# An embedding tower with two interaction layers: products three tiles wide, rotations by DMA, new engine orders

**Profile.** One profiled execution on the slowest core, in us unless ns is written; L12 is line 12 of the kernel. 1 busy time (PEld: TensorE's weight loads), 2 busy tenths in 40 slices (PEclk: granted clock), 3 DMA queues, 4 the chain that ended last, 5 costly groups with the idle time before them and its releaser, 6 DMA issues.

```text
span 2475.6 us, 38091 instructions
## 1 busy us (share of the span) xinstructions
PE 2289.5 (92%) x7880; PEld 1320.3 (53%) x7880; DVE 2393.4 (97%) x4057; ACT 1543.1 (62%) x2705; POOL 2118.0 (86%) x1676
## 2 busy tenths in 40 slices
PE   1999999999999999999999999999999999999998
PEld 0555555555555555555555555555555555555553
DVE  3999999999999999999999999999999999999995
ACT  1666666666666666666666666666666666666662
POOL 5999988998899988999889998999988998787782
PEclk9999999999999999999999999999999999999999
DMA  2000000000000000000000000000000000000000
GB/s 67 5 4 5 21 0 5 4 4 21 2 4 5 4 20 3 4 4 5 19 3 5 4 4 19 4 4 5 21 1 5 4 4 21 0 0 0 0 0 0
DMA packets 40292, 19.29 MB, mean 8 GB/s; under 512 B 34801, under 2 KB 35441, under 8 KB 40114
## 3 DMA queue, kind: packets, MB, share of 16 engines
q0 software_dynamic: 8192, 8.40, 1.7%
q1 hardware_dynamic: 32050, 10.45, 1.7%
HBM read 11.49 MB, written 0.00 MB: 5 GB/s over the span
## 4 chain that ended last, share of the span: by engine, by line
DVE 35%; PE 34%; issue 15%; POOL 11%; DVEq 3%; ACT 2%; POOLq 0%; DMA 0%; ACTq 0%
DVE raw L564 14%; PE acc L308 10%; POOL low L254 9%; DVE whole L543 9%; DVE xr L613 5%; PE misc L308 5%; PE acc L322 4%; PE acc L325 4%; PE acc L323 4%; DVE parts L537 3%; PE ybank L297 2%; ACT high L446 2%; DVE z L572 1%; PE ybank L414 1%; POOL emb L238 1%
## 5 line engine op out<-in xcount | busy, mean ns | idle before, releaser
L254 POOL TENSOR_TENSOR low<-raw,high 128x512 fp32r<-128x512 f32 x1408 | 1871.9, 1357 | 243.5 <-ACT high L446 227.5
L446 ACT CAST high<-raw 128x512 fp32r<-128x512 f32 x1408 | 852.0, 618 | 503.9 <-DVE raw L564 498.5
L564 DVE TENSOR_TENSOR raw<-ybank,xr 128x512 f32<-128x512 f32 x1408 | 899.9, 675 | 4.4 <-ACT xr L459 4.4
L322 PE MATMUL acc<-high,w2h 128*128 128x512 f32 x1408 | 795.4, 565 | 0.0
L308 PE MATMUL acc<-whole,w2t 128*128 128x512 f32 x1280 | 599.9, 599 | 0.0
L325 PE MATMUL acc<-low,w2h 128*128 128x512 f32 x1408 | 554.7, 394 | 0.8 <-POOL low L254 0.8
L323 PE MATMUL acc<-high,w2l 128*128 128x512 f32 x1408 | 553.2, 393 | 0.0
L308 PE MATMUL misc<-whole,w1t 128*128 128x512 f32 x1024 | 523.4, 613 | 9.2 <-DVE whole L543 3.0
L543 DVE TENSOR_TENSOR whole<-ybank,xr 128x512 f32<-128x512 f32 x640 | 411.7, 674 | 0.0
L543 DVE TENSOR_TENSOR whole<-ybank,bsb 128x512 f32<-128x512 f32 x512 | 340.1, 685 | 8.0
L308 PEld LDWEIGHTS acc<-whole,w2t 128*128 128x128 f32 x1280 | 233.1, 190 | 195.6 <-issue 153.5
(11 more groups left out here) (50 smaller groups left out, 1302.3 us busy)
## 6 DMA issues: line engine op xcount, KB each, us to landing
emb<-land SPq DMA_DIRECT2D x7, 1024.0 KB, 5.4
land<-in_tbl,idxs POOLq DMA_INDIRECT x224, 2.4
w2t<-in_W SPq DMA_DIRECT2D x1, 1024.0 KB, 6.2
emb<-in_tbl,idxs POOLq DMA_INDIRECT x32, 2.4
wt<-in_W_top SPq DMA_DIRECT2D x1, 512.0 KB, 6.1
w1t<-in_W1a SPq DMA_DIRECT2D x1, 320.0 KB, 3.7
whole<-in_W1b SPq DMA_DIRECT2D x1, 256.0 KB, 4.6
wt<-in_W_top SPq DMA_DIRECT2D x1, 256.0 KB, 5.7
```

Of the source, the lines that this page charges most:

```text
L254: nc.gpsimd.tensor_tensor(low[:, i % PART_RING, :], raw[:, i % RAW_RING, :], high[:, i % PART_RING, :].bitcast(F32), ALU.subtract)\
L322: nc.tensor.matmul(psum, w2h[:, k, :], high[:, slot, :], start=False, stop=False)
L446: nc.scalar.copy(high[:, i % PART_RING, :], raw[:, i % RAW_RING, :]).then_inc(s_high, 1)
L564: nc.vector.tensor_tensor(raw[:, k % RAW_RING, :], y, x, ALU.mult).then_inc(s_raw, 1)
```

**Old kernel.**

| what | value |
|---|---|
| time, median of 3 runs | 2477.14 us (2476.98 to 2478.33) |
| the profiled execution's own time | 2477.76 us |
| its span | 2475.6 us |
| VectorE (DVE) busy | 2393.4 us, 97% |
| TensorE (PE) busy | 2289.5 us, 92% |
| GpSimd (POOL) busy | 2118.0 us, 86% |
| ScalarE (ACT) busy | 1543.1 us, 62% |
| chain that ended last, shares | DVE 35%, PE 34%, issue 15%, POOL 11% |
| copy of a tile's landing buffer by DMA, 1024 KB, issue to landing, median | 5.4 us |
| granted TensorE clock, mean | 0.997 of full speed |

**Reference program.**

```python
def cin_layer(h, h0, W, b):                        # h: (B, Hn, 64), h0: (B, 32, 64)
    Wr = W.reshape(128, Hn, 32)
    return relu(einsum('bhd,bmd,ohm->bod', h, h0, Wr) + b[None, :, None])
e = stack([tbl_f[ids[:, f]] for f in range(32)], axis=1)      # (1024, 32, 64), f32
x1 = cin_layer(e, e, W1, b1)
x2 = cin_layer(x1[:, :64], e, W2, b2)
z = sum(concatenate([x1[:, 64:], x2], axis=1), axis=-1)       # (1024, 192)
h = concatenate([z, dense_ctx], axis=1)                       # (1024, 208)
h = relu(h @ W_top1 + b_top1); h = relu(h @ W_top2 + b_top2)
y = h @ W_top3
```

**Change tried.**

- The twelve rotated products of the second layer's split form are made in four groups of three tiles (1536 columns): one VectorE instruction with y broadcast over three rotations, one ScalarE cast, one GpSimd subtraction. Twelve are split now, and four are f32 (three of them made in one instruction).
- The rotations, by multiples of 16 rows, are made by six DMA transfers a chunk in place of three VectorE shuffles.
- The bf16 parts of the embedding are made per half tile, from and in the landing buffer; the copy of the landing buffer is gone, and GpSimd's gathers are issued in 12 of 16 chunks, after the parts of the tile before are read.
- The first layer's bias is a row of the extra tile p16, and its direct half is rectified and summed by one VectorE instruction.
- The sums over positions are kept per tile and reduced within the loop.
- The order of the work on all engines is new; 16 chunks are unrolled in the loop in place of 2.

The core of the diff:

```diff
-BETA = (31, 30, 16, 13)
-SPLITS = ((1, 0), (1, 1), (1, 2), (1, 3), (2, 1), (2, 2), (2, 3), (3, 1), (3, 2), (3, 3), (0, 3))
-RAW_RING = 11
-PART_RING = 11
-GATHER_IN = PER_TILE - 3
+TURN = 16
+EXTRAS = 24
+EXTRA_Y, EXTRA_B = slice(0, EXTRAS), slice(32, 32 + EXTRAS)
+WIDE = XS - 1
+GROUPS = 4
+SPLITS = YS * WIDE
+W1_3, W_L1, W_0 = 0, 3, 7
+ROT_DONE = 16 * 2 * WIDE
+HALF_D = D // 2
+GATHERS_IN = 12
...
+        raw = sb("raw", [P, GROUPS, WIDE, N])
+        high = sb("high", [P, GROUPS, WIDE, N], F32R)
+        low = sb("low", [P, GROUPS, WIDE, N], F32R)
+        z1 = sb("z1", [P, N])
+        z2 = sb("z2", [P, N])
...
+        def thrice(tile):
+            return tile.unsqueeze(1).to_broadcast([P, WIDE, N])
...
+            def rotate(c, parity):
+                sp.wait_ge(s_x, 2 * c + 2)
+                for a in range(1, XS):
+                    turn = a * TURN
+                    sp.dma_start(xr[0:P - turn, parity, a, :], xr[turn:P, parity, 0, :]).then_inc(s_rot, 16)
+                    sp.dma_start(xr[P - turn:P, parity, a, :], xr[0:turn, parity, 0, :]).then_inc(s_rot, 16)
+            with sp.Fori(0, CHUNKS, 2) as c:
+                rotate(c, 0)
+                rotate(c + 1, 1)
...
+            def low_part(c, k):
+                n = c * GROUPS + k
+                pool.wait_ge(s_high, n + 1)
+                nc.gpsimd.tensor_tensor(low[:, k, :, :], raw[:, k, :, :], high[:, k, :, :].bitcast(F32), ALU.subtract)\
+                  .then_inc(s_low, 1)
+            def iteration(c, g, t=None):
+                if t is not None and g == 0:
+                    next_rows(t + 1)
+                for k in range(GROUPS):
+                    if t is not None and g == 0 and k == GROUPS - 1:
+                        pool.wait_ge(s_parts, 2 * t + 3)
+                    low_part(c, k)
+                if t is None:
+                    return
+                for f in range(min(g, GATHERS_IN) * FIELDS // GATHERS_IN, min(g + 1, GATHERS_IN) * FIELDS // GATHERS_IN):
...
+        def pe_iteration(pe, c, g, t):
...
+            def use_split(of, k, last=False):
+                n = of * GROUPS + k
+                j = (k + 1) % YS
+                psum = acc2[:, (g + 1) % 2 if last else parity, :]
+                pe.wait_ge(s_high, n + 1)
+                for a in range(WIDE):
+                    nc.tensor.matmul(psum, w2h[:, j * WIDE + a, :], high[:, k, a, :], start=False, stop=False)
+                    nc.tensor.matmul(psum, w2l[:, j * WIDE + a, :], high[:, k, a, :], start=False, stop=False)
+                pe.wait_ge(s_low, n + 1)
+                for a in range(WIDE):
+                    done = nc.tensor.matmul(psum, w2h[:, j * WIDE + a, :], low[:, k, a, :], start=False,
+                                            stop=last and a == WIDE - 1)
+                done.then_inc(s_sused, 1)
+            if live(c):
+                pe.wait_ge(s_w123, c + 1)
+                if past(c - 1):
+                    pe.wait_ge(s_z2, c - 1)
+                for j in range(1, YS):
+                    nc.tensor.matmul(sum2, w2w[:, j, :], whole[:, W1_3 + j - 1, :], start=(j == 1), stop=False)
+            if live(c + 1):
+                if live(c):
+                    pe.wait_ge(s_raw, c * GROUPS + 1)
+                make_y(1, 1)
+            if live(c - 1):
+                use_split(c - 1, GROUPS - 1, last=True)
+            if live(c + 1):
+                use_l1(0)
+                if live(c):
+                    pe.wait_ge(s_raw, c * GROUPS + 2)
+                make_y(1, 2)
+                if live(c):
+                    pe.wait_ge(s_raw, c * GROUPS + 3)
+                make_y(1, 3)
+                pe.wait_ge(s_p16, c + 2)
+                nc.tensor.matmul(misc[:, :], w16[:, :], p16[:, :], start=False, stop=False)
+                use_l1(1)
+                use_l1(2)
+                use_l1(3)
+            if live(c):
+                use_split(c, 0)
...
+        def first_part(lo, hi):
+            nc.scalar.copy(parts[:, lo:hi, 0, :].rearrange("p d f -> p f d"), land_top[:, :, lo:hi, 1]).then_inc(s_first, 1)
+        def middle_part(act, lo, hi, piece):
+            act.wait_ge(s_rest, piece)
+            nc.scalar.copy(parts[:, lo:hi, 1, :].rearrange("p d f -> p f d"), land_top[:, :, lo:hi, 1]).then_inc(s_mid, 1)
+        def act_iteration(act, c, g, t):
+            def high_part(of, k):
+                n = of * GROUPS + k
+                act.wait_ge(s_raw, n + 1)
+                if past(n - (GROUPS - 1)):
+                    act.wait_ge(s_sused, n - (GROUPS - 1))
+                nc.scalar.copy(high[:, k, :, :], raw[:, k, :, :]).then_inc(s_high, 1)
+            if live(c + 1):
+                act.wait_ge(s_tp, c + 2)
+                nc.scalar.copy(stack[:, (g + 1) % 2, :], misc_b[0:PARTS * FIELDS, 0:N]).then_inc(s_stack, 1)
+            if live(c - 1):
+                high_part(c - 1, GROUPS - 1)
+            if live(c + 1):
+                act.wait_ge(s_bgen, c + 2)
+                nc.scalar.copy(bsb[:, (g + 1) % 2, :], misc[:, :]).then_inc(s_b, 1)
+            if live(c):
+                high_part(c, 0)
+            if t is not None and g == 12:
+                act.wait_ge(s_gath, t * (16 * FIELDS) + 2 * (16 * FIELDS))
+                act.wait_ge(s_tp, c - 4)
+                first_part(0, HALF_D)
+            if t is not None and g == 14:
+                act.wait_ge(s_tp, c + 2)
+                first_part(HALF_D, D)
+            if live(c + 1):
+                act.wait_ge(s_raw16, c + 2)
+                for to in (at_again, at_high):
+                    nc.scalar.copy(p16[to, :], raw16).then_inc(s_high16, 1)
+            if live(c):
+                high_part(c, 1)
+                high_part(c, 2)
+            if t is not None and g == 13:
+                middle_part(act, 0, HALF_D, 2 * t + 4)
+            if t is not None and g == 15:
+                middle_part(act, HALF_D, D, 2 * t + 5)
+            if live(c - 1):
+                act.wait_ge(s_sused, c * GROUPS)
+                sum2 = acc2[:, (g + 1) % 2, :]
+                nc.scalar.activation(sum2, sum2, ACT.Relu, bias=bias2[:, :]).then_inc(s_relu2, 1)
+            if live(c + 1):
+                act.wait_ge(s_l1sum, c * YS + 2 * YS)
+                for half in range(2):
+                    nc.scalar.activation(xr[half * HID:(half + 1) * HID, (g + 1) % 2, 0, :], misc[0:HID, :], ACT.Relu)\
+                      .then_inc(s_x, 1)
...
+        def rest_part(dve, lo, hi, piece):
+            dve.wait_ge(s_first, piece)
+            nc.vector.tensor_tensor(land[:, :, lo:hi], land[:, :, lo:hi], land_top[:, :, lo:hi, 1], ALU.subtract)\
               .then_inc(s_rest, 1)
+        def last_part(dve, lo, hi, piece):
+            dve.wait_ge(s_mid, piece)
+            nc.vector.tensor_tensor(parts[:, lo:hi, 2, :].rearrange("p d f -> p f d"), land[:, :, lo:hi],
+                                    land_top[:, :, lo:hi, 1], ALU.subtract).then_inc(s_parts, 1)
+        def dve_iteration(dve, c, g, t):
+            parity = g % 2
+            def make_split(of, k):
+                n = of * GROUPS + k
+                j = (k + 1) % YS
+                at = (g + 1) % 2 if k == GROUPS - 1 else parity
+                if past(n - (GROUPS - 1)):
+                    dve.wait_ge(s_low, n - (GROUPS - 1))
+                nc.vector.tensor_tensor(raw[:, k, :, :], thrice(ytile(j, at)), xr[:, at, 1:, :], ALU.mult).then_inc(s_raw, 1)
+            def make_l1(j):
+                nc.vector.tensor_tensor(whole[:, W_L1 + j, :], ytile(j, (g + 1) % 2), bsb[:, (g + 1) % 2, :], ALU.mult)\
+                  .then_inc(s_l1, 1)
+            def days(z, rows):
+                return z[rows, :].rearrange("p (d b) -> p b d", b=P)
+            if live(c):
+                dve.wait_ge(s_l1sum, (c + 1) * YS)
+                if g == 0:
+                    if past(t):
+                        dve.wait_ge(s_za, t)
+                    nc.vector.tensor_scalar_max(z1[direct, :], misc[direct, :], 0.0).then_inc(s_z1, 1)
+                else:
+                    nc.vector.scalar_tensor_tensor(z1[direct, :], misc[direct, :], 0.0, z1[direct, :],
+                                                   ALU.max, ALU.add).then_inc(s_z1, 1)
+            if live(c - 1):
+                make_split(c - 1, GROUPS - 1)
+            if live(c):
+                dve.wait_ge(s_x, 2 * c + 2)
+                nc.vector.tensor_tensor(whole[:, W1_3:W1_3 + WIDE, :], ybank[:, 1:YS, :], thrice(xr[:, parity, 0, :]),
+                                        ALU.mult).then_inc(s_w123, 1)
+                if g == PER_TILE - 1:
+                    dve.wait_ge(s_z1, c + 1)
+                    nc.vector.tensor_reduce(za[direct, bass.ds(t * P, P)], days(z1, direct), AX_X, ALU.add).then_inc(s_za, 1)
+            if not (isinstance(t, int) and t == TILES - 1):
+                if g == 13:
+                    rest_part(dve, 0, HALF_D, 2 * t + 4)
+                if g == 14:
```

(195 more changed lines are left out.)

350 lines of the change are left out of this document (61 added, 289 removed), and 3 rows, old and new, of the table Y_TURN.

**Outcome.** The kernel now needs 24.9% more time.

| what | before | after |
|---|---|---|
| time, median | 2477.42 us (4 runs) | 3097.35 us (4 runs, 3078.17 to 3107.60) |
| ratio after to before, 95% interval | | 1.2493 [1.2420, 1.2565] |
| span of the profiled execution | 2475.6 us | 3085.1 us |
| VectorE busy | 2393.4 us, 97% | 2478.8 us, 80% |
| GpSimd busy | 2118.0 us, 86% | 2107.3 us, 68% |

A forecast was written before the change was run, and what follows sets the result against it. It took GpSimd, at about 17.5 to 18 us a chunk, and VectorE, at 17 to 18 us, as the bounds. 128 chunks of 17.6 us make 2253 us; 90 us for start and end give 2340 us, range 2235 to 2465 us.

The forecast's parts named there:

- VectorE's work, 14.3 us a chunk: VectorE without three shuffles (2.2 us), with twelve split products in four instructions of about 1.7 us: 14.3 us a chunk before waits.
- GpSimd's work, 14.2 us and 3.2 us of gathers: GpSimd: subtractions in triples of 3.35 to 3.75 us, 14.2 us a chunk; gathers add 3.2 us in twelve of sixteen chunks.
- The period that these give, 17.6 us, set by GpSimd: Main loop: GpSimd about 17.5 to 18 us a chunk, VectorE 17 to 18 us; 17.6 us taken, against about 18.5 before.
- The rotation by DMA, 1 us late a chunk: DMA rotations replacing VectorE's shuffles: each comes about 1 us later than VectorE wants it.
- Start and end, 90 us for 128 chunks: Outside the loop's 128 chunks of 17.6 us: 90 us for start and end, with the late reductions shrinking.
- The wait for GpSimd, 1 to 2 us more a chunk: VectorE's subtraction of two SBUF operands seems to wait for GpSimd's current instruction, now 3.5 us long: 1 to 2 us more.
- such waits hide under GpSimd's gathers: Main loop: waits for GpSimd's longer instructions and the rotation were taken to hide under its gathers, leaving 17.6 us a chunk.
- The strongest way to the slower side: Main loop: waits for GpSimd and the rotation add to the gathers, 18.9 us a chunk, 2510 us; chance of slower 0.17.
- The parts in two pieces a tile: Embedding parts made per half tile: counted within VectorE's 14.3 us a chunk before waits, with no size of their own.

**Why the prediction was wrong.**

It said 2340 us, faster; the kernel took 3097 us. The main cause is one instruction: VectorE's small subtraction of two operands in SBUF, once a chunk, waits inside itself for GpSimd and stands in the middle of the loop's cycle. It took 4.62 us in the mean in place of 0.69. With one of its operands taken from PSUM instead, everything else alike (the low part of the extra tile is then left out), it took 0.70 us and the kernel 2537 us: 560 us of the 620 us. Step by step:

- **VectorE's work, 14.3 us a chunk: right.** The instructions of a plain chunk add up to 14.4 us (three-wide products 1753 ns, 1.7 us apart).
- **GpSimd's work, 14.2 us and 3.2 us of gathers: about right.** Three subtractions of 1536 columns back to back took 10.2 us, which makes 13.6 us for four, and 1.25 to 1.27 us passed from one gather to the next.
- **The period that these give, 17.6 us, set by GpSimd: about right once the wait is out.** With the PSUM operand a plain chunk took 16.85 us, with GpSimd idle for only about 0.8 us of it, against 18.56 us a chunk before. The change is thus worth 1.7 us of a plain chunk, 217 us over 127 periods, where 0.9 us was reckoned.
- **The rotation by DMA, 1 us late a chunk: too dear.** Each transfer landed in about 2.5 us, and VectorE waited 30.8 us for them in the whole run, 15.5 us with the PSUM operand.
- **Start and end, 90 us for 128 chunks: too little.** Outside the 127 periods lay 148 us, 131 us if one more plain chunk is taken off.
- **The wait for GpSimd, 1 to 2 us more a chunk: this step failed.** The prediction took it that VectorE waits for the one instruction that GpSimd has in hand, as 127 of the 128 such subtractions of the kernel before had done (1.1 us each; GpSimd had not begun when the first came). That held in 72 chunks (2.3 us). In 41 chunks it waited for three back-to-back instructions and took 9.4 to 10.2 us, so that the wait cost 3.9 us a chunk in the mean. Size is not the reason: with GpSimd's work in pieces of 512 columns the small subtraction's median rose to 10 us and the kernel took 3359 us. What the 41 share is that GpSimd began the row behind its casts, 0.39 to 1.26 us after the cast that it needed, because two or three gathers stood in front of the row; in the 72 it began 0.15 us or less after it. With the gathers moved behind the first subtraction of a chunk no small subtraction took over 2.4 us, and the kernel took 2649 us.
- **That such waits hide under GpSimd's gathers: wrong.** While VectorE waits it makes no products, so GpSimd, which kept it out, runs dry: 10.2 us of idle time after such a row, 863 us in all. The strongest way to the slower side named just this, waits that add up, but priced it at 18.9 us a chunk and 2510 us; the 41 periods that end with a long wait took 25.9 to 28.9 us.
- **The parts in two pieces a tile: only their work was counted.** Their copies and subtractions stand in a row between ScalarE and VectorE, in the order of the main loop, and wrote two bytes at a time with a step of 192 bytes: 5.3 us for 1024 elements. With the small subtraction's wait out, the chunks at the ends of the tiles took 246 us too much; writing in the order of the tile gave back 118 us of it, and 16 us more ahead of the loop. The other 128 us stay open.

The account closes: the 127 periods of the changed kernel add up to 2937 us, which is 127 x 16.85 = 2140 us, 246 us at the ends of the tiles and 551 us that went with the operand in SBUF; start and end, 148 us, make 3085 us. The kernel before needed 2357 us for the same 127 periods.

How GpSimd keeps the operands from one instruction to the next, and why a row that began on time gives them up at the first end although its next cast is done by then, was not settled. In the kernel before, VectorE got in at the next end in all 8 rows that had begun behind a gather, about 1.6 us after their cast. There it asked in the seventh of 11 short pieces, and the second to the fifth had begun only 0.08 to 0.31 us after their casts: GpSimd had caught up by then.

**What to carry to other kernels.**

A VectorE instruction with both tensor inputs in SBUF is a meeting with GpSimd: in these kernels its cost was set by GpSimd's backlog, not by its size, and it appeared as busy time of VectorE. Look at the spread of one line's durations (0.69, 2.3 and 10.2 us here), not the mean; if such an instruction is on the loop's cycle, take one input from PSUM or place GpSimd's other work so that GpSimd is waiting, not behind, when VectorE comes. Work that is taken out of every chunk and done in a few large pieces has to be priced where the pieces stand, and with the step of its writes.

**What was not expected of the hardware.**

Cutting GpSimd's instructions into thirds lengthened VectorE's small subtraction (median 2.34 to 10.06 us) instead of shortening it.

A copy of 1024 bf16 elements a partition on ScalarE took 5.3 us when it wrote every 192 bytes and 2.0 us when it wrote side by side and read with the step.

A long wait costs twice: TensorE has nothing to do in it, and the granted clock is low afterwards. These are four stretches of the changed kernel (length, TensorE's busy time and matmuls, its granted clock as a share of full speed, DMA share, GB/s), the first two during and after a long wait, the last two the same places of a chunk with a short one:

```profile
1083.00:1092.00 9.00, 0.98 (x4) 0.67 0.00 0
1092.20:1097.50 5.30, 5.24 (x8) 0.62 0.00 0
1110.00:1112.00 2.00, 1.52 (x6) 1.00 0.00 0
1112.70:1115.60 2.90, 2.89 (x7) 1.00 0.00 0
```

After TensorE had fallen idle, with 0.98 us of matmuls in 9 us, the granted clock stood at the lower level of 1.2 GHz from 1086.03 to 1096.27 us. The first layer's sums ran at a mean of 0.62, and VectorE waited 2.76 us for them, against 1.14 us at 2.4 GHz in the chunk with the short wait.
